# All steps of an eight-core cross-attention decoder kernel laid anew in its flat order

## What was changed

PLAN is written anew. It has the same steps, and so the same instructions with the same shapes, but nearly every step stands at another place between its neighbours. The lo parts of the pieces k2, wo0, cT2.0, wo3, w2.4 and w1.7 go from VectorE to GpSimd, and those of k6, w2.6, w1.4, w1.6 and w2.7 go from GpSimd to VectorE. The small load `cols` is issued before piece p2, and k0 becomes the first piece, cT0 the second.

```diff
-FIRST_LOADS = "p0 p1 p2 p3 cols p4 x0 p5 p6 p7 x1"
+FIRST_LOADS = "p0 p1 cols p2 p3 p4 x0 p5 p6 p7 x1"
...
-k0a rms0 f0 *cT0 *k0 f1 *q0 *xT0 k0b *v0 f2 q0a sumsq0 q0b f3 *xT1 v0a v0b
-s0 *cT1 q1a
-s1 rms1 *k1 e0 q1b e1 k1a sumsq1 k1b t0
-s3 *q1 v1a +v1 t1 e2 e3 v1b a0 t2 a1
-s4
-s5 m0.0 *k2 e4 *v2 k2a inv0 t3 k2b e5 q2a q2b a2 t4 a3 m0.1 nv0 rep0 *wo1
-s6 *wo0
-s7 e6 k3a k3b a4 out0 e7 v2a v2b t5
+k0a f0 *k0 rms0 *cT0 f1 *q0 *xT0 k0b *v0 f2 q0a sumsq0 q0b rms1 v0a *xT1 v0b f3
+s0 *cT1 q1a *k1
+s1 e0 sumsq1 q1b k1a e1 t0 k1b
+s3 *q1 +v1 t1 v1a e2 e3 v1b a0 t2 a1
+s4 m0.0 +k2
+s5 e4 *v2 k2a e5 inv0 t3 k2b q2a q2b a2 *wo1 t4 a3 m0.1 nv0
+s6
+s7 rep0 k3a +wo0 k3b v2a out0 rep1 e6 a4 e7 v2b wo0.0 t5
...
-s23 e22 v5b +q4 a19 wo3.0 m4.1 e23 a20 wo3.1 *cT2.0 nv4 out4
-s24 t21 *wo3 q7a rep5 t22 e24 q7b m5.0
-s25 v6a +q5 a21 inv5 v6b a22 e25 t23 zero0.0 k7a k7b
+s23 e22 v5b t20 a19 wo3.0 +q4 m4.1 e23 wo3.1 +cT2.0 a20 nv4 t21
+s24 +wo3 q7a rep5 q7b t22 e24 m5.0
+s25 a21 inv5 v6a v6b out4 e25 k7a +q5 t23 a22 k7b
...
-s46 e45 a42 +k6
-s47 t44 +q6 mask.sa1 e46 wo8.1 e47 v10a inv9 v10b a43 t45 a44 t46
+s46 res.sa0 a42 e45 rep9
+s47 t44 *k6 wo8.1 mask.sa1 a43 e46 e47 v10a a44 inv9 +q6 t45 t46
...
-s53 v11a ln0.stats +q7
-s54 a49 e53 t51
-s55 a50 e54 ln0.center t52 e55 v11b a51
-s56
-s57 m10.0 t53 e56 ln0.rsqrt a52 ln0.scale e57 t54 k12a k12b a53
-s58 t55 a54 t56 rep10 e58 inv10 ca0.0 ca0.1 a55 a56
-s59 t57
-s60 m10.1 e59 nv10 t58 e60 q12a
+s53 v11a +q7 e53 ln0.stats
+s54 a49 t51
+s55 ln0.center a50 e54 t52 e55 v11b
+s56 a51
+s57 m10.0 t53 k12a ln0.rsqrt a52 e56 t54 ln0.scale e57 k12b a53
+s58 a54 t55 inv10 t56 ca0.0 e58
+s59 rep10 ca0.1 a55
+s60 a56 t57 m10.1 nv10 e59 t58 q12a
...
-s94 t92 wo14.0 +w1.3 e94 m15.0 h1a t93
-s95 *w2.2 h1b e95 h2a t94 *w2.3 *w1.5 a92 h2b +w2.6 t95 inv15 *w2.5 a93 wo14.1 rep15 a94 +w1.4
-y1 h3a m15.1 a95 h3b nv15 out15 +w1.6
-y2 +w2.7
-y3 wo15.0 wo15.1 *w2.4 h4a h4b ln3.stats h5a h5b ln3.center h6a
-y4 *w1.7 h6b ln3.rsqrt res.ffn1
+s94 t92 wo14.0 +w1.3
+s95 e94 h1a m15.0 t93 *w2.2 e95 h1b t94 *w1.5 *w2.3 h2a inv15 h2b a92 *w2.6 t95 a93 wo14.1 *w2.5 m15.1 a94
+y1 rep15 h3a a95 *w1.4 h3b nv15
+y2 *w1.6 out15
+y3 wo15.0 wo15.1 *w2.7 h4a +w2.4 h4b h5a ln3.stats h5b ln3.center +w1.7 h6a
+y4 h6b ln3.rsqrt
...
-y10
-y11 h13a h13b ln4.center
-y12 h14a
-y13 h14b h15a h15b ln4.rsqrt ln4.scale
-y14
-y15 ln5.stats ln5.center ln5.rsqrt ln5.scale
+y10 h13a
+y11
+y12 h13b h14a h14b h15a
+y13 h15b ln4.rsqrt
+y14 ln4.scale ln5.stats ln5.center ln5.rsqrt
+y15 ln5.scale
```

More of the change, by code:

```diff
@@ L68 @@
 FILL = 6
-FIRST_LOADS = "p0 p1 p2 p3 cols p4 x0 p5 p6 p7 x1"
+FIRST_LOADS = "p0 p1 cols p2 p3 p4 x0 p5 p6 p7 x1"
 PLAN = """
-k0a rms0 f0 *cT0 *k0 f1 *q0 *xT0 k0b *v0 f2 q0a sumsq0 q0b f3 *xT1 v0a v0b
-s0 *cT1 q1a
-s1 rms1 *k1 e0 q1b e1 k1a sumsq1 k1b t0
-s2
-s3 *q1 v1a +v1 t1 e2 e3 v1b a0 t2 a1
-s4
-s5 m0.0 *k2 e4 *v2 k2a inv0 t3 k2b e5 q2a q2b a2 t4 a3 m0.1 nv0 rep0 *wo1
-s6 *wo0
-s7 e6 k3a k3b a4 out0 e7 v2a v2b t5
-s8
-s9 t6 rep1 inv1 wo0.0 *q2 e8 q3a e9 +q3 q3b t7 a5
-s10
-s11 m1.0 a6 v3a t8 e10 a7 v3b m1.1 nv1 t9 a8 +v3 e11 t10 out1 wo0.1 k4a
@@ L98 @@
-s12
[L99 to L108, removed]
-s23 e22 v5b +q4 a19 wo3.0 m4.1 e23 a20 wo3.1 *cT2.0 nv4 out4
-s24 t21 *wo3 q7a rep5 t22 e24 q7b m5.0
-s25 v6a +q5 a21 inv5 v6b a22 e25 t23 zero0.0 k7a k7b
-s26 +v4 wo4.0 wo4.1 m5.1 e26 a23
@@ L113 @@
-s27 nv5 t24 v7a out5 t25 v7b a24 wo5.0
-s28 e27 e28 wo5.1 zero0.1
-s29 t26 a25 e29 sa0.0 sa0.1 rep6 inv6 rep7 t27 m6.0 a26
-s30 t28 q8a
[L117 to L125, removed]
-s40 v9b
-s41 e40 t37 a35 sa1.0 a36 sa1.1
-s42 e41 m8.0 t38 a37 inv8 t39 rep8 e42 q10a
@@ L129 @@
-s43 q10b t40 a38 e43
-s44 m8.1 t41 a39 e44 nv8 k10a
-s45 out8 k10b a40 t42 t43 res.sa0 a41 wo8.0
-s46 e45 a42 +k6
-s47 t44 +q6 mask.sa1 e46 wo8.1 e47 v10a inv9 v10b a43 t45 a44 t46
[L134 to L138, removed]
-s53 v11a ln0.stats +q7
-s54 a49 e53 t51
-s55 a50 e54 ln0.center t52 e55 v11b a51
-s56
-s57 m10.0 t53 e56 ln0.rsqrt a52 ln0.scale e57 t54 k12a k12b a53
-s58 t55 a54 t56 rep10 e58 inv10 ca0.0 ca0.1 a55 a56
@@ L145 @@
-s59 t57
-s60 m10.1 e59 nv10 t58 e60 q12a
[L147 to L167, removed]
+k0a f0 *k0 rms0 *cT0 f1 *q0 *xT0 k0b *v0 f2 q0a sumsq0 q0b rms1 v0a *xT1 v0b f3
+s0 *cT1 q1a *k1
+s1 e0 sumsq1 q1b k1a e1 t0 k1b
+s2
+s3 *q1 +v1 t1 v1a e2 e3 v1b a0 t2 a1
[3 more added lines that the diff above has]
+s7 rep0 k3a +wo0 k3b v2a out0 rep1 e6 a4 e7 v2b wo0.0 t5
@@ new lines @@
+s8
+s9 inv1 *q2 t6 e8 e9 q3a +q3 q3b a5 t7
+s10 m1.0 e10 a6 v3a a7
+s11 t8 v3b m1.1 nv1 rep2 +v3 inv2 t9 e11 a8 t10 wo0.1 k4a out1
+s12
+s13 k4b a9 m2.0 e12 q4a q4b e13 a10 t11 wo1.0
+s14 q5a +k3 t12 q5b wo1.1 a11 a12
+s15 e14 e15 m2.1 t13 nv2 v4a v4b rep3
+s16
+s17 out2 t14 t15 m3.0 a13 e16 inv3 k5a k5b a14 wo2.0 a15
+s18 e17
+s19 m3.1 t16 k6a e18 e19 k6b t17 nv3
+s20 rep4 +k4 *wo2 wo2.1
+s21 inv4 t18 a16 q6a e20 out3 e21 q6b a17 m4.0 a18 t19
+s22 v5a
+s23 e22 v5b t20 a19 wo3.0 +q4 m4.1 e23 wo3.1 +cT2.0 a20 nv4 t21
@@ new lines @@
+s24 +wo3 q7a rep5 q7b t22 e24 m5.0
+s25 a21 inv5 v6a v6b out4 e25 k7a +q5 t23 a22 k7b
+s26 wo4.0 zero0.0
+s27 wo4.1 +v4 m5.1 e26 a23 nv5 t24 out5 t25 v7a v7b a24 rep6 e27 wo5.0
+s28
+s29 e28 wo5.1 t26 inv6 e29 a25 sa0.0 sa0.1 zero0.1 t27 m6.0 rep7 a26
+s30 t28 q8a
+s31 q8b k8a e30 k8b m6.1 a27 nv6 +v5 a28 t29 out6 v8a v8b mask.sa0 wo6.0 e31 t30 inv7 +k5
+s32 t31 a29 wo6.1 e32
+s33 m7.0 q9a
+s34 +wo4 e33 q9b e34 a30
+s35 m7.1 t32 a31 nv7 e35 t33 out7
+s36 k9a k9b e36
+s37 t34 e37 a32 zero1.0 a33 wo7.0 e38
@@ new lines @@
+s38 zero1.1 wo7.1
+s39 t35 t36 e39 a34 v9a
+s40 v9b
+s41 e40 inv8 t37 a35 sa1.0 a36 sa1.1
+s42 e41 rep8 m8.0 t38 t39 e42 a37 +wo5 q10a
+s43 q10b t40 e43
+s44 m8.1 a38 t41 e44 a39 nv8 k10a a40
+s45 out8 k10b t42 t43 a41 wo8.0
+s46 res.sa0 a42 e45 rep9
+s47 t44 *k6 wo8.1 mask.sa1 a43 e46 e47 v10a a44 inv9 +q6 t45 t46
+s48 m9.0 v10b
+s49 +v6 k11a e48 t47 a45 k11b a46 m9.1 nv9 a47 e49
+s50 t48 q11a out9
+s51 q11b t49 a48 e50 wo9.0 e51 res.sa1
+s52 t50 e52 wo9.1
+s53 v11a +q7 e53 ln0.stats
+s54 a49 t51
@@ new lines @@
+s55 ln0.center a50 e54 t52 e55 v11b
[4 more added lines that the diff above has]
+s60 a56 t57 m10.1 nv10 e59 t58 q12a
+s61 e60 q12b out10
+s62 a57 v12a e61 t59 v12b
+s63 a58 a59 *k7 e62 mask.ca0 wo10.0 t60 e63 +wo6
+s64 wo10.1 t61 e64 rep11
+s65 q13a t62 inv11 a60 +v7
+s66 res.ca0 e65 q13b m11.0 k13a
+s67 e66 t63 a61 k13b t64 a62 m11.1 nv11 a63 e67 t65 v13a
+s68 out11 a64 v13b e68
+s69 t66 wo11.0 wo11.1 a65 +cT2.1 ln1.stats t67 e69
@@ L168 @@
+s70 a66 t68 ln1.center k14a
+s71 e70 ln1.rsqrt a67 t69 e71
+s72 ln1.scale k14b rep12 a68 a69 t70 e72
+s73 ca1.0 inv12 t71 ca1.1 a70
+s74 e73 m12.0 t72 +w1.0 e74 v14a a71
+s75 m12.1 v14b res.ca1 a72 nv12 e75 t73
+s76 t74
+s77 out12 e76 q14a q14b a73
+s78 e77 a74 +w2.0 t75 t76
+s79 e78 wo12.0 a75 mask.ca1 inv13 wo12.1 e79
+s80 t77 q15a +wo7
+s81 e80 a76 a77 m13.0 t78 e81
 s82 t79 q15b e82 a78
-s83 m13.1 nv13 t80 a79 k15a e83
-s84 out13 rep13 k15b t81 t82 e84 a80
+s83 m13.1 a79 nv13 t80 e83 k15a
+s84 out13 k15b t81 t82 e84 rep13 a80
@@ L171 @@
 s85 +w2.1 wo13.0 e85
[L172 to L179, removed]
-s94 t92 wo14.0 +w1.3 e94 m15.0 h1a t93
-s95 *w2.2 h1b e95 h2a t94 *w2.3 *w1.5 a92 h2b +w2.6 t95 inv15 *w2.5 a93 wo14.1 rep15 a94 +w1.4
-y0
-y1 h3a m15.1 a95 h3b nv15 out15 +w1.6
-y2 +w2.7
-y3 wo15.0 wo15.1 *w2.4 h4a h4b ln3.stats h5a h5b ln3.center h6a
@@ L186 @@
-y4 *w1.7 h6b ln3.rsqrt res.ffn1
-y5 h7a ln3.scale h7b
-y6 ffn1.0 ffn1.1
-y7 h8a h8b ln4.stats h9a h9b h10a h10b
-y8 h11a h11b
-y9 h12a h12b
-y10
-y11 h13a h13b ln4.center
-y12 h14a
-y13 h14b h15a h15b ln4.rsqrt ln4.scale
-y14
-y15 ln5.stats ln5.center ln5.rsqrt ln5.scale
+s86 wo13.1 e86 ln2.stats t83 ln2.center ln2.rsqrt rep14 a81 t84
+s87 +w1.2 m14.0 a82
+s88 t85 a83 v15a +w1.1 ln2.scale e87 e88 a84 inv14 t86 v15b
+s89 t87 a85
+s90 a86 t88 e89 ffn0.0 a87 e90
+s91 ffn0.1 t89 res.ffn0 e91 a88
+s92 m14.1 t90 nv14 h0a e92 a89 t91
@@ new lines @@
+s93 out14 h0b a90 e93 a91
+s94 t92 wo14.0 +w1.3
+s95 e94 h1a m15.0 t93 *w2.2 e95 h1b t94 *w1.5 *w2.3 h2a inv15 h2b a92 *w2.6 t95 a93 wo14.1 *w2.5 m15.1 a94
+y0
+y1 rep15 h3a a95 *w1.4 h3b nv15
+y2 *w1.6 out15
+y3 wo15.0 wo15.1 *w2.7 h4a +w2.4 h4b h5a ln3.stats h5b ln3.center +w1.7 h6a
+y4 h6b ln3.rsqrt
+y5 h7a res.ffn1 ln3.scale h7b
+y6 ffn1.0 ffn1.1
+y7 h8a h8b h9a ln4.stats h9b h10a
+y8 h10b h11a h11b
+y9 ln4.center h12a h12b
+y10 h13a
[3 more added lines that the diff above has]
+y14 ln4.scale ln5.stats ln5.center ln5.rsqrt
```

## What the kernel has to compute

```python
# x, ctx: (16, 256, 512) fp32
normed = x * rsqrt(mean(x * x) + 1e-6) * norm_w
x = x + softmax(heads64(normed @ wq) @ heads64(ctx @ wk).T) @ heads64(ctx @ wv) @ wo   # L0: 16 heads of 64
for q_in, kv in ((x, x), (layernorm(x + first), ctx)):                                 # SA, then CA: 16 heads of 32
    ...                      # q, k, v with biases, mask, softmax, projection with bias
x = layernorm(x + attended)
x = layernorm(x + relu(x @ w1.T + b1) @ w2.T + b2)                                     # FFN, 512 -> 2048 -> 512
```

## Where the time went without the edit

| | before |
|---|---|
| median of 3 runs | 441.56 us |
| profiled execution, its time | 442.46 us |
| profiled execution, span of its slowest core | 440.7 us |
| spans of the 8 cores | 437.7 to 440.7 us |
| TensorE (PE) busy | 423.1 us, 96% of the span |
| VectorE (DVE) busy | 321.0 us, 73% |
| ScalarE (ACT) busy | 304.4 us, 69% |
| GpSimd (POOL) busy | 130.6 us, 30% |
| granted TensorE clock, mean | 0.994 to 0.997 |

### Its profile

The page is one execution under the profiler, slowest core; times in us unless marked ns, Lnnn a source line. Parts: engine busy times, 40 slices in busy tenths (PEclk is TensorE's granted clock), DMA queues, the critical chain, the costliest instruction groups (busy, mean ns, idle before and its releaser), DMA issues.

```text
span 440.7 us, 9110 instructions; the slowest of 8 cores (437.7 to 440.7 us)
## 1 busy us (share of the span) xinstructions
PE 423.1 (96%) x3184; PEld 394.5 (90%) x3184; DVE 321.0 (73%) x772; ACT 304.4 (69%) x777; POOL 130.6 (30%) x167
## 2 busy tenths in 40 slices
PE   6999999999999999999999999889999999999992
PEld 6999998999998999999899999889889889899872
DVE  2798876688777689797999889978998636331226
ACT  3579776687776597988787886988889753322241
POOL 0134022202223053226250245440562354221002
PEclk9999999999999999999999999999999999999998
DMA  7934421051331076507460665054651541000002
GB/s 218 300 105 148 142 97 49 22 194 50 103 135 32 22 179 174 150 20 201 115 160 0 165 197 131 1 144 145 144 176 55 186 141 45 1 1 1 0 1 95
DMA packets 18029, 46.75 MB, mean 106 GB/s; under 512 B 2752, under 2 KB 3520, under 8 KB 17984
## 3 DMA queue, kind: packets, MB, share of 16 engines
q1 hardware_dynamic: 17984, 46.17, 36.0%
HBM read 32.53 MB, written 1.05 MB: 76 GB/s over the span
## 4 chain that ended last, share of the span: by engine, by line
PE 87%; DVE 7%; ACT 3%; DMA 2%; issue 2%; SPq 0%; ACTq 0%; DVEq 0%
PE job L285 50%; PE out L817 9%; PE probsT L654 8%; PE scores L285 5%; PE probsT L285 4%; PE scores L794 4%; PE scores L772 3%; PE job L654 2%; DMA stage<-in_w 2%; ACT probs L949 1%; DVE pT_lo L1221 1%; DVE scores L1208 1%; DVE x L1312 1%; DVE x L1302 1%; DVE region L1163 0%
## 5 line engine op out<-in xcount | busy, mean ns | idle before, releaser
L285 PE MATMUL job<-region,ring 128*128 128x256 f32 x960 | 126.4, 285 | 2.1 <-DVE ring L1029 2.1
L285 PEld LDWEIGHTS job<-region,ring 128*128 128x128 f32 x960 | 118.8, 191 | 4.1 <-DVE ring L1029 2.4
L1032 POOL TENSOR_TENSOR ring<-stage,ring 128x1024 fp32r<-128x1024 f32 x25 | 60.0, 2406 | 87.8 <-ACT ring L889 76.2
L1221 DVE TENSOR_TENSOR pT_lo<-probsT,pT_hi 128x512 fp32r<-128x512 f32 x96 | 65.3, 684 | 12.4 <-ACT pT_hi L958 11.9
L958 ACT ACTIVATE pT_hi<-probsT 128x512 fp32r<-128x512 f32 x96 | 57.1, 599 | 20.5 <-PE probsT L654 16.4
L949 ACT ACTIVATE probs<-scores,neg_max 128x256 f32<-128x256 f32 x128 | 59.6, 478 | 5.7 <-DVE neg_max L1208 2.7
L654 PE MATMUL probsT<-ident,probs 128*128 128x128 f32 x384 | 56.8, 273 | 0.0
L817 PE MATMUL out<-pT_hi,region 128*128 128x256 f32 x192 | 54.3, 305 | 1.1 <-DVE pT_lo L1221 1.1
L1208 DVE CUSTOM_DVE_ANT_0 scores<-scores,mask_add 128x256 f32<-128x256 f32 x128 | 51.5, 443 | 0.9 <-PE scores L794 0.8
L285 PE MATMUL job<-ring,region 128*128 128x256 f32 x384 | 51.5, 285 | 0.0
L817 PE MATMUL out<-pT_lo,region 128*128 128x256 f32 x192 | 49.8, 282 | 0.0
(11 more groups left out here) (145 smaller groups left out, 753.3 us busy)
## 6 DMA issues: line engine op xcount, KB each, us to landing
stage<-in_w SPq DMA_DIRECT2D x47, 512.0 KB, 4.1
pack<-nat SPq DMA_DIRECT2D x96, 128.0 KB, 2.4
rows_sb<-in_rows SPq DMA_DIRECT2D x3, 768.0 KB, 6.7
stage<-in_acts SPq DMA_DIRECT2D x4, 512.0 KB, 4.5
rows_sb<-in_acts SPq DMA_DIRECT2D x2, 512.0 KB, 11.3
x<-in_x SPq DMA_DIRECT2D x2, 512.0 KB, 11.5
out<-x SPq DMA_DIRECT2D x4, 256.0 KB, 2.0
rows_sb<-in_w SPq DMA_DIRECT2D x1, 512.0 KB, 10.4
```

The source lines that it names most:

```text
L285: mm = pe.matmul(out, lhs[a], rhs[b], start=first and n == 0, stop=last and n == 2)
L1032: ins = eng.tensor_tensor(lo[:, rest], raw[:, rest], hi[:, rest], ALU.subtract)
L1221: dve.tensor_tensor(pT[1][:, g % 2, :, :], two(probsT_ps[g % 2]), pT[0][:, g % 2, :, :], ALU.subtract).then_inc(s_pT_lo, 1)
```

## Expected

The prediction took TensorE as the bound, busy for 423.1 of 440.7 us. From 441.56 us it took off 1.5 us saved and added 0.7 us of new waits, giving 440.8 us, range 438.4 to 443.0 us.

## Timing with the edit

The edit hardly moved the run time (-0.48%).

| | before | after |
|---|---|---|
| median of 4 runs each | 441.72 us | 439.63 us (439.03 to 439.86) |
| ratio after to before | | 0.9952, 95% interval 0.9934 to 0.9969 |
| profiled execution: slowest core, all cores | 440.7 us, 437.7 to 440.7 | 438.1 us, 436.0 to 438.1 |
| TensorE busy, slowest core | 423.1 us | 421.3 us |
| VectorE busy, slowest core | 321.0 us | 327.9 us |

The changed kernel is 0.5% faster, 2.1 us, and the interval is 1.4 to 2.9 us. In some executions of these kernels the cores of one die have a lower granted clock and take longer; all comparisons here leave those out. TensorE is busy for less time with the same 3184 matmuls, and VectorE for 6.9 us more with one instruction record fewer.

What follows compares the result with a forecast made beforehand.

Steps and rivals of the forecast that it cites:

- Only the idle time can move: Whole kernel: no instruction is removed, so TensorE's 423.1 us busy stay and a new order can move only 17.6 us idle.
- 1.5 us saved in the dense middle, 0.7 us lost in new waits, 0.8 us in all: Between 210 and 350 us, about 5 us TensorE idle: reordering scores, exponentials and attention saves 1.5 us, new short waits cost 0.7.
- The strongest way to slower is that the waits for exponentials double: Dense middle: score matmuls' 2.8 us of waits double, nothing else saved, giving 444.4 us; chance of slower by over 0.2%: 0.22.
- Nothing at the start, 0.0 to 0.3 us: First 15 us, 3.7 us idle: both first pieces are still needed, whichever is first, so 0.0 to 0.3 us expected.
- The end is the same in both orders: Last FFN steps and last layernorm, which begins after the wait for the last hidden lo part: claimed to stay as before.
- Moving k2, wo0 and wo3 to GpSimd buys nothing unless they come late: Subtractions moved to GpSimd, 2.4 us each: TensorE has no idle there, so relieving VectorE gains nothing unless they come late.

## Looking back

### Why the prediction was right

The prediction was 440.8 us, with 438.4 to 443.0 us as the range and faster as the likeliest side; measured were 439.63 us, against 441.72 us before in the same comparison. The range and the side were right. The middle of the forecast was a gain of 0.8 us, and it was 2.1 us; the range also held no change and a small loss, so that the time fell inside it bears the parts of the sum out only in part. Where the gain would stand, in idle time alone, was wrong, and that the sum still came out on the right side is in part luck.

**Main cause.** The new positions of the steps make the gain, between the scores of heads 72 and 90. From the first projection matmul to the first FFN product a core takes 332.94 us instead of 334.60 us (means of the 8 cores). With the new order and the old division of subtractions the median there was 332.92 us, with the old order and the new division 336.50 us, and 334.52 us before. TensorE's wait of scores for exponentials fell from 2.8 us to 0.5 us, but other waits grew by almost as much, so that its idle time there fell by 0.4 us and its recorded busy time by 1.3 us. The order has to change on TensorE and on the engines that feed it together: with TensorE alone reordered from head 72 on, that stretch took 73.9 us, with the other engines alone 73.8 us, before 73.5 us, with the whole change 72.3 us.

**"Only the idle time can move."** The prediction took it that TensorE is the bound, that the 423.1 us of matmuls stay, and that only the idle 17.6 us can move. The bound is right, but this step failed. TensorE's busy time fell to 421.3 us with the same matmuls on the slowest core, and from 422.4 to 421.1 us as a mean of all eight: 1.3 us, against 0.4 us of idle time between the first projection and the first FFN product. Matmuls overlap in the profile (a 128 x 256 product is recorded with 0.28 us, and at full pace the next one ends 0.12 us behind it), so a short wait shows as busy time and not as idle time. 1.07 us of the fall stand at the first matmul of the attention steps, and 0.67 us of that are such waits: delays right behind the end of the step's own lo part, without idle time, make 0.79 us of a core's time before and 0.12 us after. What the rest of the 1.3 us is, was not settled. The mean length of these matmuls is no measure of it. It fell from 305 to 300 ns for the 192 products with pT_hi, but in both kernels the first product of an attention step is recorded with 363 ns behind a transposition and with 283 ns behind another product, and 46 of the 96 steps stand behind a transposition before, 36 after.

**"1.5 us saved in the dense middle, 0.7 us lost in new waits, 0.8 us in all."** Both terms were too small, and the stretch gave 1.66 us. As means of the 8 cores, the scores waited 2.3 us less for exponentials and the transpositions of x 0.2 us less, 2.5 us saved where 1.5 us were forecast. The new waits are 0.7 us for the transfer that packs q and k, 0.6 us of a transposition for a lo part, 0.6 us more of the attention products for theirs (1.7 against 1.1 us) and 0.2 us ahead of a projection, 2.1 us where 0.7 us were forecast. Saved and new waits leave 0.4 us, half of the 0.8 us; the other 1.3 us is the busy time, a term that the prediction put at nothing.

**"The strongest way to slower is that the waits for exponentials double."** They shrank, from 2.8 to 0.5 us. But the concern was just: a wait that goes can come back one step later. With one head's exponentials alone put ahead of another head's hi part, the score behind them began 0.78 us earlier and the step after it 0.06 us later than before, and the kernel's ratio was 1.0002.

**"Nothing at the start, 0.0 to 0.3 us."** Right: the first projection began 9.15 us into the span before and 9.10 us after, as a mean of the cores. The slowest core of the profiled execution began it at 10.82 us before and 9.77 us after. The measured 2.1 us are 0.4 us more than the 1.66 us of the middle. The mean span of the eight cores fell by about 1.7 us (436.96 us in the four runs after, 438.65 and 438.71 us in the runs of the kernel before on two chips), so the rest lies in how far the slowest core stands above the mean: 1.5 us before, 0.8 us after. What set this distance was not tested.

**"The end is the same in both orders."** It took 87.19 us both times, but only because the division changed with the order. With the new order and the old division it took 88.17 us. That the end stays was right, the reason was incomplete.

**"Moving k2, wo0 and wo3 to GpSimd buys nothing unless they come late."** Wrong in its mechanism: the prediction priced a subtraction on GpSimd as 2.4 us of an idle engine and overlooked what it does to VectorE. With the new division alone and the old order, three products of 128 x 2 elements on VectorE took 2.18, 1.64 and 1.73 us instead of 0.16 us, and the kernel was slower by 0.26% (0.11% to 0.42%). In the new order such stalls occur as well, one of 1.54 us with either division and three more of 1.29, 0.87 and 0.72 us with the new one, but there they cost TensorE nothing that shows: at head 30 the whole change stood at 134.27 us behind the first projection, with the old division at 134.39 us, and before at 134.46 us. At the first FFN product it was 0.17 us behind the old division (333.08 against 332.92 us), a difference of 0.1 to 0.2 us that comes and goes between heads 72 and 90, where no piece changed sides. VectorE's busy time rose from 321.3 to 327.8 us, as a mean of the cores, but 3.9 us of that came with the order alone (325.2 us). So the new division costs 2 us in the old order and nothing measurable ahead of the FFN in the new one, and it saves 0.98 us in the FFN.

### What to carry to other kernels

In a kernel whose TensorE is over 95% busy, judge a reordering by the start times of the same steps, from start to start, and not by the waits listed or by idle time: of 1.66 us gained only 0.4 us had been idle time, a removed wait of 0.8 us was given back one step later, and a move of one engine's list alone gained nothing where both lists together gained 1.25 us. When work moves to GpSimd, look for what VectorE does at that moment with both inputs in SBUF, however small, above all where exponentials wait for it. And test the parts of a change apart: here one part alone was a loss, and without it another place lost 1 us.

### What the runs showed of the hardware

An instruction of VectorE with both inputs in SBUF waited for GpSimd's subtraction, to its end and whatever its own size. A 128 x 2 product of two SBUF tiles took 2.18 us beside a 2.41 us subtraction on GpSimd, and ended with it. In the run with the old order and the new division, 32 such products on the eight cores began during a GpSimd subtraction, and each ended 0.01 to 0.07 us after it. A subtraction of two SBUF tiles of 128 x 512 took 1.62 us instead of 0.69 us. The other way about, one subtraction of GpSimd that began 0.65 us ahead of the end of a VectorE subtraction took 2.90 us instead of 2.40 us. VectorE's subtraction that reads one operand from PSUM kept its time in the same run, at most 693 ns in 96 cases, of which 14 lay wholly inside a GpSimd subtraction:

```profile
L1221 DVE TENSOR_TENSOR pT_lo<-probsT,pT_hi x96: 629/684/693, 28.5 to 349.4; 128x512 fp32r<-128x512 f32 x96
```

The Trainium skill, page "SBUF — State Buffer", section "SBUF: two separate sides", states that the port pair that VectorE and GpSimd share is held exclusively for a whole instruction, by a VectorE operation with two SBUF inputs or by a GpSimd operation that reads SBUF, whichever starts first, and that the other one waits. The trace agrees, with 2.18 us for a product that takes 0.16 us otherwise.
